# Eigenvector refinement of a graph network: twist in blocks of eight levels, signs chosen during refinement, sums on TensorE and a norm on ScalarE

**Trace summary.** The page is one execution under the profiler, slowest core; times in us unless marked ns, Lnnn a source line. Parts: engine busy times, 40 slices in busy tenths (PEclk is TensorE's granted clock), DMA queues, the critical chain, the costliest instruction groups (busy, mean ns, idle before and its releaser), DMA issues.

```text
span 477.5 us, 6395 instructions; the slowest of 8 cores (471.8 to 477.5 us)
## 1 busy us (share of the span) xinstructions
PE 244.1 (51%) x964; PEld 191.6 (40%) x964; DVE 426.2 (89%) x3283; ACT 158.8 (33%) x725; POOL 92.0 (19%) x167
## 2 busy tenths in 40 slices
PE   3345555565544444343333326588676400579983
PEld 1234444444332333232222223367666300467973
DVE  5999999999999999999999999997999999974365
ACT  1343443343444433332323233452333300004242
POOL 5222222222222222322222220000000000103201
PEclk9999999999999999999999999596897755568887
DMA  6500000000000000000000000000000000000001
GB/s 156 143 2 1 0 2 1 1 0 1 1 1 2 1 0 1 1 1 1 2 1 1 1 1 1 0 2 0 1 1 1 1 1 1 0 1 1 1 0 44
DMA packets 5149, 4.48 MB, mean 9 GB/s; under 512 B 466, under 2 KB 4084, under 8 KB 5108
## 3 DMA queue, kind: packets, MB, share of 16 engines
q1 hardware_dynamic: 5108, 4.08, 3.2%
HBM read 3.56 MB, written 0.52 MB: 9 GB/s over the span
## 4 chain that ended last, share of the span: by engine, by line
DVE 64%; PE 16%; POOL 10%; issue 5%; ACT 4%; POOLq 0%; DVEq 0%; ACTq 0%
POOL norm L418 9%; DVE xrow L826 6%; DVE hc L802 5%; DVE junk_v L819 5%; DVE hc L817 4%; PE bank L569 4%; DVE BQ L760 4%; PE bank L627 3%; DVE hc L811 3%; ACT junk_a L292 3%; DVE BQ L764 2%; PE bank L576 2%; DVE zt L788 2%; DVE upd L823 2%; DVE terms L1005 2%
## 5 line engine op out<-in xcount | busy, mean ns | idle before, releaser
L536 PE MATMUL bank<-BQ,prod 128*128 128x127 f32 (+62 forms) x252 | 86.9, 442 | 154.6 <-DVE zt L788 154.6
L536 PEld LDWEIGHTS bank<-BQ,prod 128*128 128x128 f32 x252 | 63.1, 311 | 182.9 <-DVE zt L788 181.8
L418 POOL TENSOR_TENSOR norm<-sumsq,half_col 128x1 f32<-128x1 f32 x126 | 72.7, 577 | 206.9 <-ACT junk_a L292 112.1
L294 ACT ACTIVATE junk_t<-xrow 128x126 f32<-128x126 f32 (+62 forms) x126 | 31.2, 247 | 79.3 <-DVE xrow L826 79.2
L569 PE MATMUL bank<-hid,WihT 128*128 128x128 f32 (+3 forms) x144 | 43.3, 463 | 12.3 <-DVE hid L901 10.6
L292 ACT ACTIVATE junk_a<-xrow 128x127 f32<-128x127 f32 (+62 forms) x63 | 17.8, 283 | 81.0 <-DVE xrow L826 79.9
L569 PEld LDWEIGHTS bank<-hid,WihT 128*128 128x128 f32 x144 | 32.4, 241 | 20.5 <-DVE hid L901 12.1
L325 ACT ACTIVATE gates<-bank,b_col 128x128 f32<-128x128 f32 (+3 forms) x72 | 27.4, 426 | 28.0 <-PE bank L576 22.1
L802 DVE SCALAR_TENSOR_TENSOR hc<-norm,hc,sumsq 128x1 f32<-128x1 f32 x126 | 27.7, 220 | 9.6 <-POOL norm L418 0.8
L764 DVE SCALAR_TENSOR_TENSOR BQ<-xrow,upd,BQ 128x127 f32<-128x127 f32 (+62 forms) x126 | 35.4, 281 | 0.0
L826 DVE SCALAR_TENSOR_TENSOR xrow<-xrow,hc,bank 128x127 f32<-128x127 f32 (+62 forms) x126 | 35.3, 280 | 0.0
(11 more groups left out here) (377 smaller groups left out, 675.8 us busy)
## 6 DMA issues: line engine op xcount, KB each, us to landing
xs<-in_x SPq DMA_DIRECT2D x2, 256.0 KB, 3.9
out<-wnat SPq DMA_DIRECT2D x4, 128.0 KB, 2.1
W_sb<-in_L_gnn_W SPq DMA_DIRECT2D x1, 192.0 KB, 3.5
Wqkv_sb<-in_L_gnn_Wqkv SPq DMA_DIRECT2D x1, 192.0 KB, 3.9
Wg_sb<-in_L_gnn_Wg SPq DMA_DIRECT2D x2, 64.0 KB
W_sb<-in_L_gnn_W SPq DMA_DIRECT2D x2, 64.0 KB, 2.5
adj_sb<-in_adj SPq DMA_DIRECT2D x1, 64.0 KB, 1.7
Wo_sb<-in_L_gnn_Wo SPq DMA_DIRECT2D x1, 64.0 KB, 2.5
```

The lines of the kernel that those rows point to most:

```text
L294: act.activation(junk_t[:, q + 1:N], xrow[k % 2][:, q + 1:N], ACT.Square, accum_out=tail[:, :])
L418: pool.tensor_tensor(norm2[:, :], sumsq4[:, :], half_col[:, :], ALU.pow).then_inc(norm_done, 1)
L536: pe.matmul(bank_y[k % 2][:, q:N], prod[:, z:z + 1].broadcast_to([N, N]), BQ[:, 0, q:N], start=True, stop=True)\
```

**Timings so far.**

- time, median of 3 runs: 475.78 us (475.71 to 475.85)
- the profiled execution, its own time: 479.35 us
- its span on the slowest core: 477.5 us
- spans of the 8 cores: 471.8 to 477.5 us
- VectorE (DVE) busy: 426.2 us, 89% of the span
- TensorE (PE) busy: 244.1 us, 51%
- ScalarE (ACT) busy: 158.8 us, 33%
- GpSimd (POOL) busy: 92.0 us, 19%
- HBM over the span: 9 GB/s

**Task.**

```python
def _layernorm(x, axis=-1, eps=1e-05):
    m = jnp.mean(x, axis=axis, keepdims=True)
    v = jnp.var(x, axis=axis, keepdims=True)
    return (x - m) / jnp.sqrt(v + eps)
...
    def _L1_gnn_ref(features, A, W1, b1, W2, b2):
        deg = jnp.sum(A, axis=0) + jnp.sum(A, axis=1) - jnp.diagonal(A)
        d_inv_sqrt = jnp.where(deg > 0, jax.lax.rsqrt(deg), 0.0)
        L = jnp.diag(deg) - A
        L_norm = d_inv_sqrt[:, None] * L * d_inv_sqrt[None, :]
        _, U = jnp.linalg.eigh(L_norm)
        agg = jnp.einsum('mn,bnd->bmd', U.T, features)
        h = jax.nn.relu(agg @ W1 + b1)
        out = h @ W2 + b2
        return jnp.einsum('nm,bmd->bnd', U, out)
...
    x = _layernorm(x + _L0_gnn_ref(x, adj, ...), axis=-1)
    x = _layernorm(x + _L1_gnn_ref(x, adj, L1_gnn_W1, L1_gnn_b1, L1_gnn_W2, L1_gnn_b2), axis=-1)
    x = _layernorm(x + _L2_gnn_ref(x, L2_gnn_W, adj, L2_gnn_bias), axis=-1)
    x = _layernorm(x + _L3_gnn_ref(x, adj, L3_gnn_Wqkv, L3_gnn_Wo), axis=-1)
```

**Modification.** The twist's tables hold the product of eight levels instead of four, so a segment has two blocks. Reciprocals of a segment are taken inside the next one, the ratios of the first four segments inside the last two, and a comparison and a product are one instruction. `back` adds the residual (xs) in PSUM by a second product with the identity; the statistics read PSUM. ScalarE scales the first norm. In the refinement, gamma is multiplied by TensorE into the same accumulation as E instead of being added to E by VectorE; the second step updates UT alone, and the sums that choose the signs are taken from U as it is ahead of that step. The chain of arithmetic selections becomes predicated copies, and the sign is multiplied in with the last update of UT. The spare products ahead of the signed transpose are four instead of ten. In the diff "..." stands where lines are left out, among them most of the removed ones, which the listing above shows.

```diff
-BLOCK = 4
+BLOCK = 8
...
+            def first_norm(L):
+                act.wait_ge(LN[0]["shift"], L + 1)
+                for b in range(GB):
+                    ins = act.activation(X1[L][:, b, :], bank1(L, 0)[:, b * N:(b + 1) * N], ACT.Identity,
+                                         bias=shift[L][:, b:b + 1], scale=rstd[0][L][:, b:b + 1])
+                ins.then_inc(LN[0]["out"], 1)
+            first_norm(0)
+            act.wait_ge(basis_done, 1)
+            act.activation(zt[:, :], bank[1][:, 0:N], ACT.Copy).then_inc(basis_copied, 1)
+            act.wait_ge(basis_copied, 1)
+            act.activation(onehot[:, :], zt[:, :], ACT.Square).then_inc(basis_squared, 1)
+            first_norm(1)
...
-                    mm = pe.transpose(bank1(L, 0)[:, b * N:(b + 1) * N], HS[L][:, b, :], ident[:, :])
+                    o = bank1(L, 0)[:, b * N:(b + 1) * N]
+                    pe.matmul(o, HS[L][:, b, :], ident[:, :], start=True, stop=False)
+                    mm = pe.matmul(o, ident[:, :], xs[L][:, b, :], start=False, stop=True)
...
+                last = r == REFINE - 1
                 pe.wait_ge(rf_in, 3 * r + 1)
                 pe.matmul(bank[4][:, 0:N], lap[:, :], U[:, :], start=True, stop=True).then_inc(rf_AU, 1)
                 pe.matmul(bank[3][:, 0:N], U[:, :], U[:, :], start=True, stop=True).then_inc(rf_S, 1)
+                if last:
+                    pe.matmul(bank[1][:, 0:N], U[:, :], BQ[:, 1, :], start=True, stop=True).then_inc(basis_done, 1)
                 pe.wait_ge(rf_in, 3 * r + 2)
                 pe.matmul(bank[5][:, 0:N], U[:, :], AU[:, :], start=True, stop=True).then_inc(rf_C, 1)
+                pe.wait_ge(rf_gamma, r + 1)
+                if not last:
+                    pe.matmul(bank[4][:, 0:N], UT[:, :], gam[:, :], start=True, stop=False)
+                pe.matmul(bank[6][:, 0:N], gam[:, :], UT[:, :], start=True, stop=False)
                 pe.wait_ge(rf_in, 3 * r + 3)
-                pe.matmul(bank[4][:, 0:N], UT[:, :], E[:, :], start=True, stop=True).then_inc(rf_UE, 1)
...
-            keep_clock(10)
+                if not last:
+                    pe.matmul(bank[4][:, 0:N], UT[:, :], E[:, :], start=False, stop=True).then_inc(rf_UE, 1)
+                pe.matmul(bank[6][:, 0:N], E[:, :], UT[:, :], start=False, stop=True).then_inc(rf_EU, 1)
+            keep_clock(4, 3)
...
+            products = cmpb[:, :, :].rearrange("p a b -> p (a b)")
+            part = [products[:, 2 * N * k:2 * N * (k + 1)].rearrange("p (j r c d) -> p j r c d", r=2, c=2, d=2) for k in range(2)]
+            part8 = [products[:, 2 * N * k:2 * N * (k + 1)].rearrange("p (b r c d) -> p b r c d", r=4, c=2, d=2)
+                     for k in (2, 3)]
+            by_half = lambda a: a.rearrange("p (b e) c d -> p b e (c d)", e=2)
+            quads = lambda row: G8[:, :, row:row + BLOCK + 1:BLOCK, :, :].rearrange("p b e c d -> p b e (c d)")
             for r in range(2):
-                v.tensor_copy(G4[:, :, r, :, :], first[:, :, r, :, :])
+                v.tensor_copy(quads(r), by_half(first[:, :, r, :, :]))
                 for k in range(2):
                     ins = v.tensor_tensor(part[k][:, :, r, :, :], second[:, :, r, k, :].unsqueeze(2).broadcast_to([N, N // 4, 2, 2]),
                                           first[:, :, k, :, :], ALU.mult)
             link(ins)
             for r in range(2):
-                ins = v.tensor_tensor(G4[:, :, 2 + r, :, :], part[0][:, :, r, :, :], part[1][:, :, r, :, :], ALU.add)
+                ins = v.tensor_tensor(quads(2 + r), by_half(part[0][:, :, r, :, :]), by_half(part[1][:, :, r, :, :]), ALU.add)
             link(ins)
...
-                    at_guarded = guarded(s_ - 2, s_ - 1)
+            for r in range(4):
+                for k in range(2):
+                    ins = v.tensor_tensor(part8[k][:, :, r, :, :],
+                                          G8[:, :, BLOCK + r, k, :].unsqueeze(2).broadcast_to([N, BLOCKS, 2, 2]),
+                                          G8[:, :, 2 + k, :, :], ALU.mult)
+            v.tensor_scalar(from_end[:, :], iota_f[:, :], -1.0, float(N), ALU.mult, ALU.add)
+            link(ins)
+            link(v.tensor_tensor(G8[:, :, 4:BLOCK, :, :], part8[0], part8[1], ALU.add))
...
+            for s_ in range(SEGMENTS):
+                P, start, half = poly1[:, s_, :, :], poly1[:, s_, 0:2, :], poly1[:, s_, BLOCK:BLOCK + 2, :]
+                def block_terms(i):
+                    return link.mark(v.tensor_tensor(
+                        terms8[:, :, :, :], G8[:, 2 * s_ + i, 0:BLOCK, :, :],
+                        P[:, BLOCK * i:BLOCK * i + 2, :].unsqueeze(1).broadcast_to([N, BLOCK, 2, 2]), ALU.mult))
+                def block_state(i):
+                    return link.mark(v.tensor_tensor(P[:, BLOCK * i + 2:BLOCK * i + BLOCK + 2, :], terms8[:, :, 0, :],
+                                                     terms8[:, :, 1, :], ALU.add))
                 if s_ > 0:
                     link.need(at_state)
+                    link.need(at_scale)
                     at_start = link.mark(v.tensor_tensor(start, poly1[:, s_ - 1, SEG:SEG + 2, :],
                                                          scl[:, 0:2].unsqueeze(1).broadcast_to([N, 2, 2]), ALU.mult))
-                    if s_ > 1:
-                        link.need(at_guarded)
-                        inverted(s_ - 2, s_ - 1)
+                    at_guarded = guarded(s_ - 1)
                     link.need(at_start)
-                blocks = SEG // BLOCK
...
-                        link.need(at_state)
+                at_terms = block_terms(0)
+                if s_ > 0:
+                    link.need(at_guarded)
+                    inverted(s_ - 1, UPPER)
+                link.need(at_terms)
+                at_state = block_state(0)
+                if s_ >= SEGMENTS - 2:
+                    ratios(s_ % 2, True, HALF)
+                link.need(at_state)
+                at_mags = link.mark(v.scalar_tensor_tensor(mags[:, :, 0:2], half, -1.0, half, ALU.mult, ALU.max))
+                at_terms = block_terms(1)
+                link.need(at_mags)
+                at_mag = link.mark(v.scalar_tensor_tensor(mags[:, 0, 0:2], mags[:, 0, 0:2], TINY, mags[:, 1, 0:2],
+                                                          ALU.max, ALU.max))
+                if s_ >= SEGMENTS - 2:
+                    ratios(s_ % 2, False, HALF)
+                link.need(at_terms)
+                at_state = block_state(1)
+                if s_ < SEGMENTS - 1:
+                    link.need(at_mag)
+                    at_scale = link.mark(v.reciprocal(scl[:, 0:2], mags[:, 0, 0:2]))
+                if s_ > 0:
+                    at_lower = inverted(s_ - 1, LOWER)
+            REST = slice(SEGMENTS // 2, SEGMENTS)
             link.need(at_state)
-            at_guarded = guarded(N // SEG - 2, N // SEG)
...
-            link(v.tensor_tensor(gam[:, :], gam[:, :], dxs[:, :], ALU.subtract))
+            link.need(guarded(SEGMENTS - 1))
+            link.need(inverted(SEGMENTS - 1, (1, SEG + 2)))
+            ratios(1, True, REST)
+            at_forth = ratios(0, True, REST)
+            ratios(1, False, REST)
+            link.need(at_forth)
+            at_less = link.mark(v.tensor_tensor(gam[:, :], QFB[:, 1, :], dxs[:, :], ALU.subtract))
+            ratios(0, False, REST)
+            link.need(at_less)
+            link(v.tensor_tensor(gam[:, :], gam[:, :], QFB[:, 0, :], ALU.add))
...
-            at_smallest = link.mark(v.tensor_scalar(zt[:, :], zt[:, :], es[:, 8:9], None, ALU.is_le))
+            at_smallest = link.mark(v.scalar_tensor_tensor(zt[:, :], zt[:, :], es[:, 8:9], from_end[:, :], ALU.is_le, ALU.mult))
             v.scalar_tensor_tensor(E[:, 0:N - 1], RFB[:, 0, 0:N - 1], -1.0, E_rep[:, 0:N - 1], ALU.mult, ALU.mult)
             link.need(at_smallest)
-            link(v.tensor_tensor(zt[:, :], zt[:, :], from_end[:, :], ALU.mult))
...
+            def first_stats(L, graphs):
+                v.wait_ge(pB["back"], L + 1)
+                for b in graphs:
+                    ins = v.bn_stats(stats[L][:, b, :], bank1(L, 0)[:, b * N:(b + 1) * N])
+                if GB - 1 in graphs:
+                    ins.then_inc(LN[0]["stat"], 1)
+            def norm_shift(i, L):
+                v.wait_ge(LN[i]["rstd"], L + 1)
+                v.scalar_tensor_tensor(shift[L][:, :], mv[i][L][:, :, 0], -1.0, rstd[i][L][:, :], ALU.mult, ALU.mult)\
+                    .then_inc(LN[i]["shift"], 1)
...
-            def residual(L):
...
-                v.tensor_tensor(X1[L], by_graph(bank1(L, 0)[:, :]), xs[L], ALU.add).then_inc(LN[0]["in"], 1)
...
-            link(v.tensor_tensor(es[:, 13:14], es[:, 13:14], es[:, 12:13], ALU.mult))
+            link.mark(v.reciprocal(es[:, 13:14], es[:, 10:11]))
+            at_sign_E = link.mark(v.tensor_scalar(sgn_E, couplings, 0.0, 2.0, ALU.is_ge, ALU.mult))
+            first_stats(0, range(1))
+            link.need(at_sign_E - 1)
```

(152 more changed lines are left out.)

85 lines of the change are left out of this document (4 added, 81 removed).

**Forecast.** VectorE's stream of short, mostly dependent operations was taken to bound the kernel from the last LSTM step to the first product with the eigenvectors: 475.8 - 4.0 - 3.0 - 3.3 + 2.0 = 467.5 us, within 464.5 to 470.5 us.

**Outcome.** The edit saved 1.7% of the run time.

The kernel takes 467.91 us (467.58 to 468.24, 4 runs) against 475.81 us (475.71 to 475.97, 4 runs) before: 7.9 us less, ratio 0.9834 with a 95% interval of 0.9819 to 0.9848. The profiled execution took 468.24 us, its span on the slowest core is 466.4 us, and the spans of the eight cores are 463.8 to 466.4 us.

The account below looks back on a forecast made before the run.

Parts of the forecast that it names:

- Twist: Eigenvalue search: blocks of eight cut a segment from 1.95 to 1.35 us; with larger tables and shared ratios, net 4.0 us less.
- Refinement: Eigenvector refinement steps: VT and UT wait less (1.3 us), statistics leave U's path (0.8), gamma on TensorE (0.9); 3.0 us less.
- gamma on TensorE: In each refinement step, takes out a dependent addition and an increment; 0.9 us less in both steps.
- Signs: Last E product to signed UT: 5.82 us falls to some 2.5 us with most of the choice made earlier; 3.3 us less.
- The clock: First graph products: with four spare products instead of ten, part of them runs at 1.2 GHz; 2.0 us more.
- The strongest way to the other side: Behind the signs: 1.2 GHz for most of 50 us gives back over 11 us, ending at 477 us; slower given 0.03.

**Why the prediction was right.**

The forecast was 467.5 us, and 467.9 us was measured. The main cause of the gain is a shorter chain of dependent VectorE instructions between the search for the eigenvalues and U: 10.5 us by the traces of the slowest cores (U is copied at 416.90 us instead of 427.45 us). Of it 2.6 us are given back, because the first graph products now start at 1.2 GHz. The difference is 8.0 us, and 7.9 us were measured. The two parts of the change run apart bear this out: with the twist in blocks of eight alone the kernel was 1.1% faster than the kernel before on the same chip (interval 0.7 to 1.5%), with refinement and signs alone 1.4% (0.9 to 1.9%), and with both, on another chip, 1.9% (1.7 to 2.2%). Cores whose last stretch was not at the lower clock of 0.81 (see below) had spans of 473.3 us in the mean in the kernel before, 468.8 us with the twist alone and 469.3 us with refinement and signs alone; on the other chip it was 473.0 us before and 465.0 us with the whole change. Within the refinement and signs nothing was run apart: their split is read from the traces. The terms missed by 0.4 to 0.6 us each, and these misses in part cancel in the sum.

- Twist, forecast 4.0 us less, measured 4.4 us. The argument was that a segment of 16 levels costs its dependent steps of 0.2 us, five for nine, with something added for the instructions put in between. Rows twice as wide still took 0.17 us, and a segment took 1.29 us instead of 1.95 us, where 1.35 us were estimated. The larger tables cost 1.68 us for 1.7 us.
- Refinement, forecast 3.0 us less, measured 2.6 us. The step of 0.8 us for statistics that stood ahead of the update of U came out as 0.9 us. VT (the vectors, transposed) and UT no longer wait behind the residual and a long reciprocal, which gave 1.2 us for 1.3 us (norm of z to the first E: 6.52 us before, 5.31 us after). The over-sized term is gamma on TensorE, 0.9 us for both steps: from writing E to the product with it, each step lost 0.3 us (1.79 to 1.47 us in the second), 0.6 us in both. And from the updated U to the second E nothing was won (2.57 and 2.62 us): AU is written 0.17 us sooner behind U, but the product for the signs now stands ahead of the product with AU on TensorE. Before, then after (product with AU, E; product for the signs, product with AU, E):

```profile
418.31 0.80 PE L606 MATMUL bank<-AU,U 128*128 128x128 f32 x2
419.14 0.29 DVE L1264 TENSOR_TENSOR E<-bank,rec 128x128 f32<-128x128 f32 x1
```

```profile
411.15 0.63 PE L628 MATMUL bank<-BQ,U 128*128 128x128 f32 x2
...
411.58 0.64 PE L630 MATMUL bank<-AU,U 128*128 128x128 f32 x2
...
412.42 0.28 DVE L1346 TENSOR_TENSOR E<-bank,rec 128x128 f32<-128x128 f32 x1
```

- Signs, forecast 3.3 us less, measured 3.7 us: the signed UT is written 2.09 us behind the start of the last product, for the 2.5 us that were estimated. The copy behind it comes 0.2 us later than it did, as the transpose takes 0.47 us instead of 0.33 us. That was not in the sum.
- The clock, forecast 2.0 us more, measured 2.6 us. That four spare products do not bring TensorE to 2.4 GHz ahead of the graph products was right, and the effect of the spare products was shown from both sides. In the kernel before, four instead of ten raised the time from U to the first sum from 7.1 us to between 8.7 and 9.6 us. In the changed kernel, nine spare products in the idle gaps brought it from 9.6 or more on most cores to 7.1 us on all. The term was under-sized: 16 matmuls take 1.73 us more, the wide products behind them most of the rest. The picture behind it, that the clock is at 0.50 until the spare products have run, fits the kernel before, where it rose shortly before they ended (0.50 until 426.5 us on the slowest core). In the changed kernel it was otherwise: the slowest core was at 1.00 from 413 us on, its four spare products included, and back at 0.50 after TensorE had idled for most of the time to the graph products.
- What the prediction did not see is the clock of the last 43 us. Its rows came from an execution that took 479.35 us, in which six cores ran that stretch at 0.81, while its sum started from timed executions of 475.8 us. It took no term from that stretch, and so the sum held; as it did not speak of this, that is luck. A comparison of the two profiled spans would have given 11.1 us. The shorter tail in that comparison, 3.1 us, is no part of the 7.9 us: on the cores of the profile of before that were granted 1.00, the last stretch takes 39.5 to 39.6 us, as after. That the timed executions of that comparison had no core at 0.81 there is inferred from their 475.7 to 476.0 us: on another chip four executions of the kernel before took 475.8 to 476.1 us, and no core of them had a mean clock below 0.91.

The strongest way to the other side, 1.2 GHz for most of the last 50 us, did not occur: the clock is 1.00 from 424 us on.

The Trainium skill, page "TensorE: Matmul & The Clock Gate", Part 1, names a level of 13/16 of the clock, a peak-current limit that strikes a whole die. The 0.81 of the traces agrees with the level.

**What to carry to other kernels.**

In this chain of small dependent VectorE instructions the count of steps was the cost (0.2 us each at 8 and at 16 elements per partition), so a table computed ahead that takes nine steps to five paid for itself: 1.7 us for eight more products and a sum, against 4.9 us won. Where a shorter VectorE stretch feeds a TensorE stretch, look at what TensorE does in the gaps ahead of it: here a stretch that started at 1.2 GHz took back a quarter of the gain. Before two profiled spans are subtracted, compare each with its kernel's timed executions and read the granted clock of the last stretch on all cores. Where some cores are at a lower clock, compare the others with each other: their mean spans showed the price of four spare products instead of ten (473.3 to 475.8 us) when the medians (479.98 and 478.76 us) did not.

**What the runs showed that was not expected.**

- The 0.81 comes in pairs of cores (0 and 1, 2 and 3, 4 and 5, 6 and 7), costs 3.1 us over the last 43 us (about 1 us more where the 7 us ahead of them are at 0.81 too), and differs from execution to execution of one kernel.
- It struck kernels unequally. The change had no core at a mean clock below 0.917 in its ten executions. With ten spare products instead of four, three of six executions had a core below 0.90 and took 468.6 to 471.6 us, and with spare products in the gaps two of four did. So spare products gave 2.5 us in some executions and lost as much or more in others, and the medians of the three kernels lie within 1.0 us (467.39 to 468.39 us). A start at 1.2 GHz does not rule it out: with refinement and signs alone, one execution in four had it (476.37 us), with a mean clock of 0.88 on cores 6 and 7. What sets it stays open. Counted by the mean clocks of all executions whose cores are on record, cores at 0.81 came in 30 of 39 executions of kernels whose graph products do not start at 1.2 GHz, and in 4 of 24 of those whose products do. The start of those products is not the whole of it: in the profiled execution of before, cores 2, 3, 6 and 7 were at 0.81 long before them. Core 2, then core 4, in the LSTM stretch:

```profile
330.00:340.00 10.00, 8.62 (x43) 8.03 (x42) 8.94 (x56) 4.04 (x12) 0.00 (x0) 0.81 0.00 1
```

```profile
330.00:340.00 10.00, 8.44 (x46) 7.24 (x44) 9.34 (x59) 3.85 (x13) 0.00 (x0) 1.00 0.00 1
```

- On a chip where the kernel before is often at 0.81 the change gains more than its chain: 9.5 us by the medians (477.85 to 468.39 us) on the one chip where both were run again, of which 8.0 us are left between cores that were not at 0.81.
- The clock rose to 1.00 at 413 us, in the middle of the second refinement step, and was back at 0.50 when the graph products began 4 us later. On core 0 of the same execution it did not rise there, and U to the first sum took 8.95 us instead of 9.6 to 9.8 us.
